# Feed-forward part and second attention of a transformer kernel in one block, with the attention's opening placed between the last chunks' products

**Profiler page.** One profiled execution on the slowest core, in us unless ns is written; L12 is line 12 of the kernel. 1 busy time (PEld: TensorE's weight loads), 2 busy tenths in 40 slices (PEclk: granted clock), 3 DMA queues, 4 the chain that ended last, 5 costly groups with the idle time before them and its releaser, 6 DMA issues. The chain is left out here.

```text
span 739.3 us, 15587 instructions
## 1 busy us (share of the span) xinstructions
PE 641.6 (87%) x5538; PEld 534.8 (72%) x5538; DVE 464.7 (63%) x1246; ACT 354.4 (48%) x991; POOL 281.0 (38%) x276
## 2 busy tenths in 40 slices
PE   5698899999999999999679369999967799988995
PEld 5676778878787887888569246666646688887885
DVE  5669777575767658577748468778766733344431
ACT  3365456465656646565644135655532222254431
POOL 3055557343434433334310074434500177015662
PEclk8999999999999999999999679999985699999999
DMA  9210500000000000000027623433310011325311
GB/s 290 66 65 1 96 2 1 7 0 7 0 7 0 7 0 0 0 0 1 1 74 197 178 71 84 109 89 90 83 43 31 8 51 31 77 65 139 51 16 18
DMA packets 54698, 38.02 MB, mean 51 GB/s; under 512 B 4853, under 2 KB 49961, under 8 KB 54652
## 3 DMA queue, kind: packets, MB, share of 16 engines
q1 hardware_dynamic: 46924, 28.67, 14.3%
q0 software_dynamic: 7152, 7.51, 5.4%
q10 hardware_dynamic: 576, 1.25, 0.5%
HBM read 16.56 MB, written 6.38 MB: 31 GB/s over the span
## 5 line engine op out<-in xcount | busy, mean ns | idle before, releaser
L378 POOL TENSOR_TENSOR probs<-probs,rec 128x1024 f32<-128x1024 f32 x64 | 121.2, 1894 | 217.7 <-DVE rec L854 217.7
L464 ACT ACTIVATE probs<-psS,nmx 128x256 f32<-128x256 f32 x256 | 118.2, 481 | 3.4 <-DVE nmx L845 3.3
L2239 DVE TENSOR_TENSOR m_a<-m_s,m_psU 128x256 f32<-128x256 f32 (+1 forms) x96 | 42.2, 443 | 66.0 <-ACT m_s L2054 65.8
L845 DVE TENSOR_REDUCE nmx<-psS 128x4 f32<-128x1024 f32 x64 | 77.6, 1214 | 1.1 <-PE psS L615 1.1
L2054 ACT ACTIVATE m_s<-m_psG 128x256 f32<-128x256 f32 (+1 forms) x96 | 38.3, 402 | 83.0 <-PE m_psU L1947 83.0
L615 PE MATMUL psS<-k,q 64*128 64x256 f32 x512 | 72.3, 402 | 3.4 <-ACT probs L464 3.4
L626 PE MATMUL psT<-ident,probs 128*128 128x128 f32 x512 | 67.3, 275 | 0.0
L474 ACT COPY probs<-psT 128x512 f32<-128x512 f32 x64 | 37.5, 586 | 53.7 <-PE psT L626 51.1
L452 ACT ACTIVATE q<-psM,cols 128x256 f32<-128x256 f32 x64 | 26.9, 471 | 73.6 <-PE psM L551 73.5
L642 PE MATMUL psM<-probs,v 128*64 128x128 f32 x512 | 53.4, 284 | 9.1 <-DVE probs L850 7.0
L1932 POOL DMA_INDIRECT out<-m_eo,m_token x24 | 38.0, 1583 | 57.2 <-ACT m_eo L2070 34.0
(11 more groups left out here) (295 smaller groups left out, 1646.5 us busy)
## 6 DMA issues: line engine op xcount, KB each, us to landing
s_kc<-k1T SPq DMA_DIRECT2D x16, 256.0 KB
s_k_blocks<-k1T SPq DMA_DIRECT2D x64, 48.0 KB
s_q_blocks<-s_q1T POOLq DMA_DIRECT2D x64, 48.0 KB, 2.2
sgu_raw<-in_L_ffn_rg SPq DMA_DIRECT2D x8, 256.0 KB, 3.5
sgu_raw<-in_L_ffn_ru SPq DMA_DIRECT2D x8, 256.0 KB, 4.1
rd<-in_L_ffn_rd SPq DMA_DIRECT2D x8, 256.0 KB, 4.9
s_k_blocks<-zeros SPq DMA_DIRECT2D x1, 2048.0 KB, 13.7
s_q_blocks<-zeros SPq DMA_DIRECT2D x1, 2048.0 KB, 9.8
```

The lines of the kernel that those rows point to most:

```text
L378: pool.tensor_tensor(part, part, rec[:, unit % 2, :].rearrange("p (h k) -> p h k", k=1).to_broadcast([P, 4, 256]), ALU.mult).then_inc(prob ...
L464: last = act.activation(pr[:, slot, r, i, :], psS[:, unit, r, 256 * i:256 * i + 256], ACT.Exp, bias=nmx[:, unit, h:h + 1], accum_out=total ...
L845: dve.tensor_reduce(nmx[:, unit, :], psS[:, unit, :, :].rearrange("p r (i k) -> p (r i) k", i=2), AX_X, ALU.max, negate=True).then_inc(max ...
L2239: dve.tensor_tensor(dst, s[:, k % 2, 0:n], psU[:, k % 2, 0:n], ALU.mult).then_inc(a_ready, 1)
```

**Old kernel.**

| | us |
|---|---|
| median of 3 runs (lowest to highest) | 740.61 (740.6 to 741.57) |
| the profiled execution's own time | 741.1 |
| its span | 739.3 |
| PE busy | 641.6 (87%) |
| DVE busy | 464.7 (63%) |
| ACT busy | 354.4 (48%) |
| POOL busy | 281.0 (38%) |

**Computes.**

```python
x = x + first_attention(layernorm(x), ctx)      # 16 heads of 64
# feed-forward part, with a second layernorm inside
def ffn(x):
    h = layernorm(x) * gamma + beta
    y = silu(h @ w1 + b1)                        # 128 -> 512
    return x + 0.5 * (y @ w2 + b2)
x = x + ffn(layernorm(x))
# second attention, 16 heads of 8
def second_attention(queries, context):
    q = queries @ Wq + bq
    k, v = split(context @ Wkv + bkv)
    attn = softmax(q @ k.T / sqrt(8))
    return (attn @ v) @ Wo + bo
x = x + second_attention(layernorm(x), ctx)
x = x + mixture_of_experts(layernorm(x))         # 8 experts, 2 per row, and a shared one
```

**Change tried.** The feed-forward part becomes a set of closures that are called in the second attention's block, so that one block has both. The attention's banks become views of the feed-forward part's, and several of its buffers views of feed-forward buffers that are free by then (queries in `wq`, probabilities in `y`, and others). In each engine's queue the attention's opening stands between the feed-forward part's last chunks; the first two query projections have a bank each, and the first four scores a bank each. The blanks and the first keys are issued ahead of the experts' loads. The row statistics of tiles 0 to 7 are split into two runs of four tiles.

```diff
@@ transformer
+        m.halves = wq
-        feed_forward(nc, m)
+        feed_forward_and_second_attention(nc, m)
         front.close()
-        second_attention(nc, m)
@@ SyncE: before, in the feed-forward block
-                m.load_experts(sp)
-                m.blank_blocks(sp)
@@ SyncE: after, in the common block
+                m.blank_blocks(sp)
+                m.load_experts(sp)
                 chunks(sp, chunk)
@@ buffers and banks of the second attention
-        psum = lambda name, shape: ctx.enter_context(nc.psum_tensor(name, shape, F32))
+        ff = feed_forward(nc, m, ctx)
-        q1T = sb("s_q1T", [P, 2, G, 256], F32R)
+        q1T = m.halves[:].rearrange("p a (g n) -> p a g n", g=G)
-        pT = sb("s_pT", [P, 4, G * S])
-        oT = sb("s_oT", [P, 4 * S])
+        pT = ff.y[:, 0]
+        oT = ff.h
-        psS, psE = psum("s_psS", [P, 2, 512]), psum("s_psE", [P, 2, 512])
-        psO, psR = psum("s_psO", [P, 512]), psum("s_psR", [P, 512])
-        psM, psN = psum("s_psM", [P, 512]), psum("s_psN", [3 * H, 512])
+        psS, psE = m.psY[:, 0:2, :], m.psY[:, 2:4, :]
+        psO, psR = m.psZ[:, 0, :], m.psZ[:, 1, :]
+        psM, psN = m.psH[:, 0, :], m.psH[0:3 * H, 1, :]
+        def bank_of(n):
+            return m.psH[:, 1, :] if isinstance(n, int) and n == 1 else psM
+        def bank_of_scores(unit):
+            return m.psY[:, unit, :] if isinstance(unit, int) and unit < AHEAD else None
@@ TensorE
                 def project_q(n, half):
-                    opened(n)
+                    opened(1 if isinstance(n, int) and n in (1, 2) else n)
@@ TensorE, scores
-                    at_least(pe, max_ready, unit - 1)
-                    pe.matmul(psS[:, t % 2, :], ...
+                    if isinstance(unit, int) and unit < AHEAD:
+                        pe.wait_ge(ff.y_ready, 12 + unit + 1)
+                        dst = bank_of_scores(unit)
+                    else:
+                        at_least(pe, max_ready, unit - 1)
+                        dst = psS[:, t % 2, :]
+                    pe.matmul(dst, ...
@@ TensorE, order (before: up(1) ... up(3), down(2), down(3) in the feed-forward block)
+                up(1)
+                transpose_in(2)
+                down(0)
+                up(2)
+                transpose_in(3)
+                down(1)
                 transpose_inputs(0, 0)
+                up(3)
                 project_q(1, 0)
                 project_q(2, 1)
-                transpose_inputs(3, 1)
+                down(2)
                 pe.wait_ge(misc_done, 3)
                 pe.wait_ge(keys_in[0][0], 80)
                 for u in range(AHEAD):
                     scores(u, 0, 0, u)
+                down(3)
+                transpose_inputs(3, 1)
                 transpose_maxima(0)
@@ ScalarE, order
+                silu(0)
+                silu(1)
+                scale_h(2)
+                silu(2)
+                scale_h(3)
                 hi_x(0)
+                silu(3)
                 hi_q(1, 0)
                 hi_q(2, 1)
                 hi_x(3)
@@ VectorE, order
+                norms(2)
+                last_rows.moments(EARLY, B)
+                last_rows.finish()
+                norms(3)
+                lo_of_h(2)
+                prepare(0)
+                ff_residual(0)
+                chain.wait()
+                first_rows.finish()
                 normalise(0)
+                lo_of_h(3)
                 lo_x(0, 1)
-                normalise(1)
+                prepare(1)
+                ff_residual(1)
                 lo_q(1, 0, 0, 2)
                 lo_q(2, 1, 0, 3)
-                lo_x(3, 4)
+                normalise(1)
+                prepare(2)
                 for u in range(AHEAD):
                     row_max(u, 0, u)
                 split_maxima(0, 0)
+                ff_residual(2)
+                lo_x(3, 4)
+                prepare(3)
@@ VectorE, in the first chunk of the attention's loop
+                        if c.first and w == 0:
+                            ff_residual(3)
+                            chain.wait()
+                        if c.first and w == 1:
+                            next_rows.finish()
```

More of the change, by code:

```diff
@@ L990, in transformer, with feed_forward @@
         prepare_blocks(nc, m, blocks_of_second)
-        feed_forward(nc, m)
+        feed_forward_and_second_attention(nc, m)
         front.close()
-        second_attention(nc, m)
         blocks_of_second.close()
         mixture(nc, m, T, out)
-def feed_forward(nc, m):
+def feed_forward(nc, m, ctx):
     B, D = m.x.shape[1], m.x.shape[2]
     CH, N = 4, 4 * P
-    CHUNKS = B // CH
     FT = m.w2f.shape[1]
[L1004 to L1018, removed]
-                m.load_experts(sp)
-                m.blank_blocks(sp)
[L1023 to L1123, removed]
-                chain.add(dve.tensor_scalar(b2h[:], m.b2_bc[:], 0.5, None, ALU.mult))
[L1125 to L1141, removed]
@@ new lines, in feed_forward @@
+    sb = lambda name, shape, dt=F32: ctx.enter_context(nc.sbuf_tensor(name, shape, dt))
+    sem = lambda name: ctx.enter_context(nc.semaphore(name))
+    n1 = sb("f_n1", [P, CH, D])
+    n2 = sb("f_n2", [P, CH, D])
+    h = sb("f_h", [P, N])
+    y = sb("f_y", [P, 2, FT, N])
+    b2h = sb("f_b2h", [P, D])
+    hT, psH, psY, psZ = m.hT, m.psH, m.psY, m.psZ
+    n2_ready, hT_ready, y_full = m.n2_ready, m.hT_ready, m.y_full
+    h_full, h_copied = sem("f_h_full"), sem("f_h_copied")
+    y_ready, z_full, z_read = sem("f_y_ready"), sem("f_z_full"), sem("f_z_read")
@@ new lines, in feed_forward, with tensor_parts, transpose_in, up @@
+    ff = Shared()
+    ff.n1, ff.n2, ff.h = n1, n2, h
+    ff.y, ff.y_ready, ff.z_full, ff.z_read = y, y_ready, z_full, z_read
+    def tensor_parts(pe):
+        def transpose_in(c):
+            pe.wait_ge(n2_ready, c + 1)
+            for t in range(CH):
+                last = pe.transpose(psH[:, c % 2, t * P:(t + 1) * P], n2[:, t, :], m.ident[:])
+            last.then_inc(h_full, 1)
+        def up(c):
+            pe.wait_ge(hT_ready, c + 1)
+            for f in range(FT):
+                pe.wait_ge(y_ready, (c - 1) * FT + f + 1)
+                lh, ll = m.w1f[:, 0, f * P:(f + 1) * P], m.w1f[:, 1, f * P:(f + 1) * P]
+                pe.matmul(psY[:, f, :], lh, hT[:, c % 2, 0, :], start=True, stop=False)
+                pe.matmul(psY[:, f, :], lh, hT[:, c % 2, 1, :], start=False, stop=False)
+                pe.matmul(psY[:, f, :], ll, hT[:, c % 2, 0, :], start=False, stop=True).then_inc(y_full, 1)
+        def down(c):
+            at_least(pe, z_read, c - 1)
+            pe.wait_ge(y_ready, (c + 1) * FT)
+            for t in range(CH):
+                for f in range(FT):
+                    last = pe.matmul(psZ[:, c % 2, t * P:(t + 1) * P], y[:, c % 2, f, t * P:(t + 1) * P], m.w2f[:, f, :],
+                                     start=f == 0, stop=f == FT - 1)
+            last.then_inc(z_full, 1)
+        return transpose_in, up, down
@@ new lines, in scalar_parts, with scale_h, silu @@
+    def scalar_parts(act):
+        def scale_h(c):
+            act.wait_ge(h_full, c - 1)
+            act.wait_ge(hT_ready, c)
+            act.wait_ge(y_full, (c - 1) * FT)
+            for dst in (h[:], hT[:, c % 2, 0, :]):
+                last = act.activation(dst, psH[:, c % 2, :], ACT.Identity, scale=m.cols[:, m.gamma:m.gamma + 1],
+                                      bias=m.cols[:, m.beta:m.beta + 1])
+            last.then_inc(h_copied, 1)
+        def silu(c):
+            for f in range(FT):
+                act.wait_ge(y_full, c * FT + f + 1)
+                at_least(act, z_full, c - 1)
+                act.activation(y[:, c % 2, f, :], psY[:, f, :], ACT.Silu,
+                               bias=m.cols[:, m.f1_bias + f:m.f1_bias + f + 1]).then_inc(y_ready, 1)
+        return scale_h, silu
@@ new lines, in vector_parts, with norms, lo_of_h, prepare @@
+    def vector_parts(dve, chain):
+        def norms(c):
+            if c == 3:
+                dve.wait_ge(h_full, 1)
+            for t in range(CH):
+                i = c * CH + t
+                last = dve.tensor_scalar(n2[:, t, :], m.x[:, i, :], m.mean_var[:, i, 0:1], m.rstd_both[:, i:i + 1], ALU.subtract, ALU.mult)
+            last.then_inc(n2_ready, 1)
+        def lo_of_h(c):
+            dve.wait_ge(h_copied, c - 1)
+            dve.tensor_tensor(hT[:, c % 2, 1, :], h[:], hT[:, c % 2, 0, :].bitcast(F32), ALU.subtract).then_inc(hT_ready, 1)
+        def prepare(c):
+            if c == 0:
+                chain.add(dve.tensor_scalar(b2h[:], m.b2_bc[:], 0.5, None, ALU.mult))
+            rows = m.x[:, c * CH:(c + 1) * CH, :]
+            for t in range(CH):
+                i = c * CH + t
+                chain.add(dve.tensor_scalar(n1[:, t, :], m.x[:, i, :], m.mean_var[:, i, 0:1], m.rstd[:, i:i + 1], ALU.subtract, ALU.mult))
+            chain.wait()
+            chain.add(dve.tensor_tensor(rows, rows, n1[:], ALU.add)).wait()
```

(62 more changed lines are left out.)

**After the run.** New time over old: 0.9955, so close to no change.

| | before | changed kernel |
|---|---|---|
| median, 20 runs each (us) | 741.22 (738.25 to 745.79) | 737.81 (734.53 to 741.12) |
| ratio, 95% interval | | 0.9955 [0.994, 0.9969] |
| span of the profiled execution (us) | 739.3 | 734.7 |

The change gains 3.4 us by the medians, where some 8 were forecast. The part ahead of the change is the same code, yet it ends between 382.1 and 384.2 us in the profiled executions of this study. The first shifted score came at 432.12, which is 50.0 us after that mark; it now comes at 426.42, 43.1 us after it.

A forecast was written before the change was run, and what follows sets the result against it. No engine was taken to be short: a seam between the feed-forward part and the next block cost the time. 740.6 less 11 gained plus 3 given back is near 732.5; predicted 732 us, range 727 to 736.5.

The forecast's parts named there:

- A seam costs the time, and the change takes the serial chain out of it: Feed-forward to attention boundary: no engine is short; removing it moves the first shifted score from 432.1 to about 421, 11 us.
- The transfers, not the maxima, will set the first score: Second attention's opening: transfers set the first shifted score, about 421; maxima ready near 413, their copy near 413.5.
- Blanks first: Attention's opening: first fill takes 9.8 us, not 13.7, done at 392; next fills start near 400.5, in at 414.
- Queries issued and landed 5 us later, and a further 1 to 3 us for the experts' loads: After the fills at 414: value copies, query issues (2.4 us) and landing (2.0) give 419; simultaneous loads add 1 to 3.
- 3 us given back in the first chunk: First attention chunk: VectorE's last residual (1.6 us) and row statistics (2.8), where about 1.3 was idle, cost 3 us.
- The rest should only shift: Behind the first chunk: the rest of the second attention and the experts only move in time.
- The rival: GpSimd's weight split, held up by experts' loads, stalls the first two chunks over 8 us: about 742; chance of slower 0.05.

**Why the prediction was wrong.**

The main cause of the small gain: the chain of queries and maxima did leave the critical path, but transfers took its place, and they took longer than forecast. The experts' loads (2 MB) now fall into the moment in which the first queries are placed by DMA. With the DMA engines full (285 GB/s over the 9.4 us in which TensorE, VectorE and ScalarE stand still), a query transfer of 48 KB takes 6.0 us to land in place of 2.0. With about half of those loads left out and the rest put behind the queries, the first shifted score, with which the attention's loop begins, came 37.4 us after the block's start in place of 43.1, and the kernel took 733.47 us in place of 737.81. (The block's start is SyncE's first transfer in the block; before the change the score came 50.0 us after it.)

Point by point:

- "A seam costs the time, and the change takes the serial chain out of it": right. The shift is ready 28.8 us after the block's start; before, it was ready at 49.9. The forecast was 31.4. In the changed kernel it then waits 14 us for the queries.
- "The transfers, not the maxima, will set the first score": right. TensorE's wait of 14.5 us ended with the queries' landing.
- "Blanks first: the first fill takes 9.8 us, the next starts near 18.4 us after the block's start, and the fills are in 31.9 us after it": nearly right. The first took 10.0, the next started at 19.1, and the values' copy, which waits for the fills, at 33.7. From the start of these fills to that copy it took 14.6 us, and 13.6 with the loads cut: the fill of ones now shares the engines with the loads behind it.
- "Queries issued and landed 5 us later, and a further 1 to 3 us for the experts' loads": this is the step that failed. Without the loads the sum was good (forecast 36.9 us after the block's start, measured 37.4 with the loads cut). The loads cost 5.0 us, not 1 to 3: from the start of the second fills to the first score it took 23.9 us, and 18.9 with the loads cut. Of the 5.0, 4.0 lie between the values' copy and the first score. The other 0.7 of the 5.7 us between the two kernels' first scores was lost while the keys were placed, ahead of the loads; its cause is open. So the first score gained 7.0 us, not 11. The price was a guess: before, the queries went out while the DMA engines were about half busy (0.48 from 425.1 to 432.1), and their 2.0 us was taken over, with 1 to 3 us on top, for a moment in which the engines are full. The Trainium skill, in "DMA: Bandwidth & Descriptors", section "Issuing engines are not separate DMA queues", says that transfers issued by the scalar, sync or gpsimd engine all run on the same 16 DMA engines and interleave. The trace agrees: the loads are on SyncE's queue, the queries on GpSimd's, and the landing rose from 2.0 to 6.0 us.
- "3 us given back in the first chunk, by the last residual and the statistics of tiles 4 to 7": right in cause, a little small. 3.7 us were lost between the first score and ScalarE's last copy of attended values, near the loop's end. TensorE waited 3.2 us for the maxima, where the kernel before waits 1.1; the forecast left out that TensorE's granted clock was 0.50 from 442.0 to 444.5, behind that wait, so that a product of 512 columns took 0.79 us in place of 0.50. With that work put ahead of the loop, where VectorE stood idle anyway, both were gone, the stretch took 112.2 us (112.1 before the change, 115.8 in the changed kernel), and the kernel took 734.36 us.
- "The rest should only shift": right for the attention. From the second copy of values to the last the lead stays at 2.0 to 2.1 us by the trace's clock. For the experts it is not shown: behind the last copy the one profiled execution took 2.6 us less than before, and that stretch differs by up to 3.5 us between the kernels of this study.
- The rival, a stall of the weights' split on GpSimd that eats the whole gain, did not come about: the split was done 3.6 us after the first shifted score, where it had been done 5.2 us after it before. But the old order of loads and blanks, with all else changed, took 740.57 us (ratio 1.0 [0.998, 1.002]): its last copy came 1.9 us earlier than before the change, but its time shows no gain. There the split did hold up the first chunk a little: a VectorE step of the second shift took 1.19 us beside it in place of 0.18, and TensorE waited for it 1.4 us in place of 0.2.

Sum: 7.0 gained less 3.7 given back is 3.3, and the medians differ by 3.4. That they agree so closely is partly luck: the spans of the two profiled executions differ by 4.6 us. Forecast were 11 less 3. With part of the loads left out, the rest put late and VectorE's work put ahead of the loop the kernel took 729.77 us. The fastest median of a kernel that does all of the work was 734.36, so whether the forecast time can be reached with all of the loads is not shown.

**What to carry to other kernels.**

When a chain is taken off the critical path, list the transfers that its last consumer also waits for, and what else is on the DMA engines at the new moment: price a landing from a stretch with the same DMA share, not from a quiet one. Put bulk loads that nobody needs yet behind the small transfers that the next stage waits for, and look where their follow-up work then falls: here the split of the loaded weights, moved beside VectorE's short steps, left TensorE waiting 3.6 us for the maxima in place of 1.1. Put leftover VectorE work into the wait ahead of a loop, not into its first round, where it stands between a product and the next.

**What the runs showed of the hardware.**

- Small transfers on GpSimd's queue: 48 KB landed in 2.0 us (median) with the DMA engines about half busy (0.48), in 2.7 beside the placing of keys (share 0.59), and in 6.0 at a share near 1 (1.07 in the profile) with 2 MB of loads on another queue.
- A short VectorE step stretched beside GpSimd: with the split moved behind the first chunk, a root step on 128x8 elements took 1.12 us, where it takes 0.17 alone, while GpSimd subtracted 128x512 tiles (1.27 us), and the two ended within 0.03 us of one another (444.05 and 444.02). The Trainium skill, in "SBUF — State Buffer", section "SBUF: two separate sides", describes a port pair that VectorE and GpSimd hold in turn for a whole instruction, also for a VectorE instruction with two SBUF inputs against a GpSimd one that reads SBUF. The trace agrees with that: both instructions read two SBUF tiles each.
- TensorE's granted clock was 0.50, the lower level (1.2 GHz), through the 9.4 us wait, and a product of 512 columns at the head of the loop took 0.77 us against 0.40 to 0.50 once the granted clock was back at 1.00. The kernel before shows the same 0.77 at that place, so it is no part of the difference.
- A shorter wait was followed by the lower level too: TensorE was busy for 0.96 of 4.00 us (436.0 to 440.0, at 1.00), and from 442.0 to 444.5 the granted clock was 0.50 and such products took 0.79 and 0.78 us. In the kernel with VectorE's work ahead of the loop TensorE was busy for 3.92 of the 4.00 us from 436.0 on, the clock stayed at 1.00 through 443, and the products took 0.50 and 0.47.
